# A language-model tower on one core: the differential-attention stage in another order, its weights spread on the chip

### Which function is being tuned?

```python
h = h + ffn_out + bk_scale * (feats_c @ out_w + out_b)      # ends the first layer
y = layernorm(h)
q, k, v = y @ Wq + bq, y @ Wk + bk, y @ Wv + bv             # 24 sub-heads of 8; v has 12 heads of 16
attn = softmax((q * 8 ** -0.5) @ k.T)                       # for each sub-head
attn = attn[:, :, 0] - lambda_full * attn[:, :, 1]
ctx = attn @ v
ctx = ctx * rsqrt(mean(ctx * ctx) + 1e-5) * subln_w * (1 - LAMBDA_INIT)
h = h + ctx @ Wo + bo
h = h + gelu_feed_forward(layernorm(h))                     # six class tokens take experts of their own
```

### What was edited?

The diff acts on five things.

1. The order of the third stage is written anew on TensorE, VectorE, ScalarE and GpSimd, over nine sentences in place of eight. Every `scores` step now stands next to a `scores_T` step that uses the other two pairs of row groups.
2. `with_maxima` (a matmul that copies the queries to PSUM and two that add the turned maxima) becomes `maxima_T`, two transposes; the sum with the queries is a new VectorE instruction, `queries_with_max`. The small steps share banks 6 and 7 in another way, and `vv` has four buffers in place of three.
3. The query and key weights are loaded whole, and GpSimd spreads them in SBUF during the experts stage; the scaling of the weights and the memsets of the stage's buffers move there too.
4. The spectral block is no longer a block of its own: its work is the first work of the attention block. `mix(b)` now comes before `norm(b - 1)`, and the gathers have two pairs of row buffers.
5. The weights of the last stage (5.8 MB) are loaded in ten pieces from the 12th sentence on, in place of two transfers at the start of the stage.

```diff
+                    for t, name in ((wq_in, "wq1"), (wk_in, "wk1"), (self.w_vo, "wvo1"), (self.w_down, "moe0_w2")):
                         pool.dma_start(t[:], ins[name]).then_inc(T["l1_loaded"], 16)
...
-                    for c in range(2):
-                        for t in range(2):
-                            for g in range(4):
-                                pool.dma_start(wk5[:, c, t, g, 0:3 * HS]..., wk1[:, c, t, g])
-                    for s in range(NSUB):
-                        pool.dma_start(wq5[:, :, t, n // 3, HS * (n % 3):HS * (n % 3) + HS], wq1[:, :, at:at + HS])
+                    for c in range(2):
+                        for t in range(2):
+                            for n in range(3):
+                                pool.tensor_copy(wk5[:, c, t, :, HS * n:HS * n + HS], wk1[:, c, t, :, n])
+                    for s in range(NSUB):
+                        last = pool.tensor_scalar(wq5[:, :, t, n // 3, ...], wq1[:, :, at:at + HS], HS ** -0.5, None, ALU.mult)
...
@@ differential_attention, sync
-                sp.dma_start(self.w1[0:DH + 1, 0:5 * 2 * F], ins["a1"])
-                sp.dma_start(self.a2[:], ins["a2"])
+                for c in range(5):
+                    sp.wait_ge(S["mixed"], 12 + 4 * c)
+                    sp.dma_start(self.w1[0:DH + 1, at:at + 2 * F], ins["a1"][:, at:at + 2 * F])
+                    sp.wait_ge(S["mixed"], 14 + 4 * c)
+                    sp.dma_start(self.a2[:, at:at + MT * D], ins["a2"][:, at:at + MT * D])
@@ gpsimd
-                for b in range(B + 7):   # gather(b), rms(b-6), norm(b-1), mix(b)
+                for b in range(B + 8):   # gather(b), rms(b-7), mix(b), norm(b-1)
@@ vector
+                def queries_with_max(x):
+                    v.wait_ge(S["n_ps"], x + 1)
+                    v.wait_ge(S["q_in"], x + 1)
+                    if x:
+                        v.wait_ge(S["qe_in"], x)
+                    v.tensor_tensor(qn[:], ps[6][:, 0:2 * P], qp[x % 2][:], ALU.add).then_inc(S["qn_in"], 1)
@@ tensor
-                    pe.matmul(ps[7][:, 0:2 * P], ident, qp[x % 2][:], start=True, stop=False, skip_group_check=True)
                     for t in range(2):
-                        last = pe.matmul(ps[7][:, P * t:P * t + P], nm[x % 2][:, P * t:P * t + P], ident, start=False, stop=(t == 1), ...)
+                        last = pe.transpose(ps[6][:, P * t:P * t + P], nm[x % 2][:, P * t:P * t + P], ident)
```

More of the change, by code:

```diff
@@ L159, in build, with sb, places @@
             self.yslots = nc.dram_tensor("yslots", (TILES * P, D), F32, kind="Internal").ap()
-            self.S = self.sems(ctx, "dve", "act", "pool", "var", "rstd", "loaded", "w1_loaded", "w2_loaded", "l1_loaded", "slots_in", "cls_loaded", *(f"z_out{q}" for q in range(RING)))
+            self.S = self.sems(ctx, "dve", "act", "pool", "var", "rstd", "loaded", "w1_loaded", "w2_loaded", "l1_loaded", "slots_in0", "slots_in1", "cls_loaded", *(f"z_out{q}" for q in range(RING)))
+            self.own3, self.part4 = sb("own3", [P, 3]), sb("part4", [P, 12])
+            self.lam, self.ljunk = sb("lam", [P, 8]), sb("ljunk", [P, HS])
             self.embed_and_attend()
[L162 to L165, removed]
             self.w_up = sb("w_up", [P, W1])
             self.w_down = sb("w_down", [P, MT * D])
-            self.experts()
             self.a2 = self.shared[:, 0:5 * MT * D]
             self.gates_w = sb("gates_w", [DH, 4 * NCLS])
-            self.differential_attention()
+            with ExitStack() as mid:
+                def sb(name, shape, dt=F32):
+                    return mid.enter_context(nc.sbuf_tensor(name, shape, dt))
+                self.w_q = sb("w_q", [DH + 1, 4 * P])
+                self.w_k = sb("w_k", [DH + 1, 4 * P])
+                self.w_vo = sb("w_vo", [DH + 1, 2 * 2 * D])
+                self.w_sub = sb("w_sub", [DH, 2])
+                self.yT1, self.cxT1 = sb("c_yT", [DH + 1, 2 * P]), sb("c_cxT", [DH + 1, 2 * P])
+                self.vv1 = [sb(f"vv{i}", [P, H1 * 32]) for i in range(4)]
+                self.nm1 = [sb(f"nm{i}", [P, 2 * P]) for i in range(2)]
+                self.vclip, self.state = sb("vclip", [P, B]), sb("state", [P, TILES * 4])
+                self.dcomp, self.turned = ([sb(f"{n}{i}", [P, P]) for i in range(2)] for n in ("dcomp", "turned"))
+                self.fin = [sb(f"fin{i}", [P, B]) for i in range(4)]
+                self.experts()
+                self.differential_attention()
             self.feed_forward()
+    def places(self, t, even, odd, n):
+        v8 = t[:].rearrange("p (u c) -> p u c", c=8)
+        return v8[:, 0:n // 2, even:odd + 5:odd + 4 - even]
     def c(self, name, rows=slice(0, P)):
@@ L855, in _ @@
                 features(B - BATCH)
+                lam, own3, lr = self.lam, self.own3, self.r("lam")
+                i4 = self.c("ident").rearrange("p (g w) -> p g w", w=32)
+                p4 = self.part4[:].rearrange("p (n g) -> p n g", g=4)
+                for n in range(3):
+                    last = v.tensor_reduce(out=p4[:, n], in_=i4[:, :, HS * n:HS * n + HS], op=ALU.add, axis=AX)
+                own(last)
+                for n in range(3):
+                    last = v.tensor_tensor(p4[:, n], p4[:, n], i4[:, :, 24 + n], ALU.add)
+                own(last)
+                own(v.tensor_reduce(out=own3[:], in_=p4, op=ALU.add, axis=AX))
+                for i in range(2):
+                    own(v.tensor_tensor_reduce(out=self.ljunk[:], in0=lr[:, 16 * i:16 * i + 8], in1=lr[:, 16 * i + 8:16 * i + 16],
+                                               scale=1.0, scalar=0.0, op0=ALU.mult, op1=ALU.add, accum_out=lam[:, i:i + 1]))
                 for q in range(RING):
@@ L1099, in experts @@
             coef = sb("coef", [P, TILES * 4])
[L1100 to L1106, removed]
+            state, vclip, places = self.state, self.vclip, self.places
             zt = [sb(f"zt{p}", [P, D]) for p in range(2)]
@@ L1116, in experts @@
                             for p in range(2)))
[L1117 to L1120, removed]
+            wq_in, wk_in = sb("wq_in", [DH + 1, 2 * F]), sb("wk_in", [DH + 1, 4 * P])
             with nc.Block() as block:
@@ new lines, in _ @@
+                    pool.memset(self.w_q[:], 0.0)
+                    done(pool.memset(self.w_k[:], 0.0))
+                    for t in (*self.nm1, *self.vv1):
+                        last = pool.memset(t[:], 0.0)
+                    done(last)
+                    for t in self.vv1:
+                        last = pool.memset(t[:].rearrange("p (n w) -> p n w", w=32)[:, :, HV:HV + 1], 1.0)
+                    done(last)
+                    pool.wait_ge(T["l1_loaded"], 16 * (4 + 2 + 6 + MT))
@@ new lines, in _ @@
+                    for s in range(NSUB):
+                        n, t = s // 2, s % 2
+                        at = spread_column(s)
+                        last = pool.tensor_scalar(wq5[:, :, t, n // 3, HS * (n % 3):HS * (n % 3) + HS], wq1[:, :, at:at + HS], HS ** -0.5, None, ALU.mult)
+                    done(last)
+                    marks = self.w_k[DH:DH + 1, 2 * P:4 * P].rearrange("p (t g w) -> p t g w", t=2, w=32)[:, :, :, 24:27]
+                    done(pool.memset(marks, 1.0))
+                    for c in range(2):
+                        o = self.w_vo[0:DH, 2 * D + c * D:2 * D + c * D + D]
+                        last = pool.tensor_scalar(o, o, self.w_sub[:, c:c + 1], 1.0 - LAMBDA_INIT, ALU.mult, ALU.mult)
@@ L1336, in _ @@
                     down(TILES - 1, 1, more=False)
[L1339 to L1386, removed]
@@ L1547, in queries_below_max @@
                 def queries_below_max(x):
-                    act.wait_ge(S["n_ps"], x + 1)
-                    alone(qe[x % 2], ps[7][:, 0:2 * P]).then_inc(S["qe_in"], 1)
+                    act.wait_ge(S["qn_in"], x + 1)
+                    alone(qe[x % 2], qn[:]).then_inc(S["qe_in"], 1)
                 def k_evac(x):
@@ new lines, in _ @@
+                for b in range(B + 8):
+                    if valid(b - 5):
+                        exps(b - 5, 2)
+                    if valid(b - 6):
+                        context_evac(b - 6)
+                    if valid(b - 5):
+                        exps(b - 5, 3)
+                    if valid(b - 2):
+                        make_y(b - 2)
+                    if valid(b - 3):
+                        v_evac(b - 3)
+                    if valid(b - 4):
+                        queries_below_max(b - 4)
+                    if valid(b - 2):
+                        yT_evac(b - 2)
+                    if valid(b - 4):
+                        exps(b - 4, 0)
+                    if valid(b):
+                        fT_evac(b)
@@ L1591, in _ @@
+                    if valid(b - 2):
+                        q_evac(b - 2)
+                    if valid(b - 7):
+                        cxT_evac(b - 7)
+                    if valid(b - 2):
+                        k_alone(b - 2)
             @block.vector
@@ L1615, in _ @@
```

(165 more changed lines are left out.)

280 lines of the change are left out of this document (88 added, 192 removed).

### What does the profiler show before the change?

One profiled execution on the slowest core, in us unless ns is written; L12 is line 12 of the kernel. 1 busy time (PEld: TensorE's weight loads), 2 busy tenths in 40 slices (PEclk: granted clock), 3 DMA queues, 4 the chain that ended last, 5 costly groups with the idle time before them and its releaser, 6 DMA issues. The chain is left out here.

```text
span 3423.2 us, 99102 instructions
## 1 busy us (share of the span) xinstructions
PE 3200.1 (93%) x35492; PEld 2506.7 (73%) x35493; DVE 1987.2 (58%) x6033; ACT 1536.0 (45%) x4954; POOL 1135.3 (33%) x1503
## 2 busy tenths in 40 slices
PE   3999999999999999958899999689999999988998
PEld 2888888888888888747788888556666666645667
DVE  2666666666666666545544444337777777753332
ACT  1444444444444444412333333236777777752222
POOL 1223333333333333256600000037666666630000
PEclk9999999999999999979999999769999999989999
DMA  6000000000000000056511111110000000001000
GB/s 131 8 11 18 18 18 18 18 18 18 17 17 18 18 18 18 13 112 37 47 41 40 41 40 41 35 70 22 17 18 18 18 18 18 18 3 17 22 19 20
DMA packets 88238, 96.65 MB, mean 28 GB/s; under 512 B 25294, under 2 KB 80352, under 8 KB 87391
## 3 DMA queue, kind: packets, MB, share of 16 engines
q0 software_dynamic: 21600, 36.28, 6.6%
q1 hardware_dynamic: 66272, 55.42, 5.9%
HBM read 56.97 MB, written 33.82 MB: 27 GB/s over the span
## 5 line engine op out<-in xcount | busy, mean ns | idle before, releaser
L1204 ACT ACTIVATE hT<-bank,wb 128x128 f32<-128x128 f32 x816 | 225.8, 375 | 461.5 <-ACTq L1200 461.5
L1633 DVE TENSOR_REDUCE nm<-bank 128x3 f32<-128x384 f32 x512 | 261.5, 553 | 138.1 <-PE bank L1772 138.1
L1454 POOL DMA_INDIRECT yrow<-yslots,yrows x128 | 140.5, 1098 | 539.4 <-POOLq L1339 498.7
L1314 PE MATMUL bank<-shared,hT 128*128 x1632 | 301.5, 335 | 1.6 <-issue 1.0
L106 POOL TENSOR_TENSOR ln_ve<-ln_mv,consts 128x1 f32<-128x1 f32 x192 | 36.1, 188 | 775.0 <-POOLq L105 775.0
L1314 PEld LDWEIGHTS bank<-shared,hT 128*128 128x128 f32 x1632 | 261.5, 190 | 18.8 <-issue 3.7
L485 ACT ACTIVATE shared<-bank,nmax 128x128 f32<-128x128 f32 x768 | 269.5, 398 | 3.1 <-ACTq L482 2.5
L1510 ACT ACTIVATE ex<-bank 128x384 f32<-128x384 f32 x512 | 224.0, 495 | 77.9 <-PE bank L1784 77.9
L1772 PE MATMUL bank<-ke,qp 32*128 32x384 f32 x1024 | 241.6, 547 | 8.7 <-DVE nm L1633 1.3
L1784 PE MATMUL bank<-shared,kp 32*128 32x384 f32 x1024 | 239.2, 542 | 0.8 <-ACT ex L1510 0.8
L1297 PE MATMUL bank<-zT,wb 128*128 128x128 f32 x1632 | 214.2, 282 | 9.4 <-PEq L1291 6.1
(11 more groups left out here) (332 smaller groups left out, 7471.9 us busy)
## 6 DMA issues: line engine op xcount, KB each, us to landing
zt<-zslots SPq DMA_DIRECT2D x136, 96.0 KB, 1.9
yslots<-yt SPq DMA_DIRECT2D x136, 96.0 KB, 1.6
out<-ob SPq DMA_DIRECT2D x16, 366.0 KB
shared<-in_moe_w SPq DMA_DIRECT2D x1, 4608.0 KB, 15.4
moe_w<-in_a SPq DMA_DIRECT2D x1, 2910.0 KB
shared<-in_a SPq DMA_DIRECT2D x1, 2880.0 KB
moe_w<-in_moe_w SPq DMA_DIRECT2D x2, 1152.0 KB
zslots<-zrow,slot_ids POOLq DMA_INDIRECT x128, 2.4
```

The costliest lines, as they stand in the source:

```text
L1204: last = act.activation(hT[p][:, P * m:P * m + P], ps[2 * p + i][:, P * k:P * k + P], ACT.Gelu_apprx_tanh, bias=wb[p][:, F + HF + m:F + HF ...
L1314: last = pe.matmul(ps[4 + p][:, 0:D], hT[p][:, P * m:P * m + P], w2[:, bass.ds(e * (MT * D) + m * D, D)], start=(m == 0), stop=(m == MT - 1))
L1633: v.tensor_reduce(out=nm[x % 2][:, at:at + 3], in_=ps[i][:, 0:N3].rearrange("p (n j) -> p n j", j=P), op=ALU.max, axis=AX, negate=True).th ...
```

### How fast was the old version?

| what | value |
|---|---|
| time, median of 3 | 3424.23 us (3423.35 to 3427.08) |
| the profiled execution, its own time | 3424.99 us |
| its span | 3423.2 us |
| PE / DVE / ACT / POOL busy over the span | 93% / 58% / 45% / 33% |
| differential attention | from 2200 to about 3050 us of the span |
| one sentence there in steady state (2556.36 to 2568.69) | 12.33 us |
| busy from 2500 to 2600 us: PE, DVE, ACT, POOL | 99.08, 73.20, 71.69, 67.29 us |
| 2150 to 2250 us (end of experts, start of attention): PE busy, granted clock | 54.67 us, 0.70 |
| 2250 to 2280 us: PE busy, granted clock | 28.91 us, 0.50 |

### What happened to the run time?

The edit saved 4.0% of the run time.

The kernel after takes 3288.34 us (median; 3285.27 to 3289.37), against 3424.64 us before: a ratio of 0.9602 with a 95% interval of 0.9591 to 0.9614, or 136 us less. The forecast was 3298 us.

What follows compares the result with a forecast made beforehand. The prediction took TensorE as the limit of the third stage, at 12.33 us a sentence. Savings of 68 + 28 + 35 - 5 = 126 us gave 3298 us, between 3262 and 3342 us.

Steps and rivals of the forecast that it cites:

- Score groups in pairs: Third stage, TensorE: all four meetings of a sentence become doubles of score groups, saving about 0.9 us a sentence.
- Maxima turned by transposes and summed on VectorE: Third stage: two plain transposes, with the sum moved to VectorE, save about 0.5 of 0.75 us a sentence.
- Waits between the engines: Third stage: the VectorE loop with TensorE and ScalarE's late masked queries add 0.3 us of waits a sentence.
- a period of 11.2 us: Third stage: a sentence takes 10.9 us plus 0.3 us of waits, in place of 12.33 us.
- what the late weights cost: Third stage: last stage's weights come later, out of the first gather's way; the forecast named no cost for this.
- the 68 us of the forecast: Third stage: 1.13 us saved in each of some 60 sentences, 68 us in all.
- The small weight transfers: Second stage: they slow the tiles for 200 us; loading two matrices whole and spreading on GpSimd returns about 28 us.
- The start of the stage: Third stage's start: spectral block alongside and weights later give 15 us, and six first sentences 20 us more.
- The ninth sentence in flight: End of the third stage: one more sentence in flight costs about 5 us.
- The rival: Third stage: the longer VectorE chain raises the period to 13.7 us, kernel 3454 us; chance of slower 0.03.

### Why was the prediction right, and where one step missed?

The time fell by 136 us (ratio 0.9602), and the forecast was 126 us less, with 3262 to 3342 us as its range. The main cause of the outcome is that TensorE needs less time for each sentence of the third stage: the score matmuls run in pairs of groups, and the maxima take a shorter step. An undisturbed sentence fell from 12.33 to 10.64 us, and the last 56 sentences gave 66.8 us. Two smaller causes, each shown alone, gave about 31 us apiece.

- **Score groups in pairs, said to save 0.9 us a sentence.** Right. With one pair put apart again in the kernel after, a sentence took 11.56 us, 0.92 more than 10.64, and the kernel 31 us more; 0.83 of the 0.92 are the score groups and their neighbours. (The forecast took 0.91 us for one such step alone, which is the length of the row; up to the next step it is 0.85.) The Trainium skill, in TensorEngine Tiling (Array Packing), section Key Properties, says that different tiles can execute loads and matmuls in parallel. The traces agree: two score steps, on four row groups, took 0.86 us together, and one step on two row groups took 0.84 us alone.
- **Maxima turned by transposes and summed on VectorE, said to save 0.5 us.** Right in size, with two terms off that cancel. The step itself fell from 0.97 to 0.28 us, where the forecast had counted 0.75 for it before. With the sum put back on TensorE the sentence took 11.11 us, 0.47 more than 10.64, because a wait behind the step shrank by 0.22 us. The kernel took 17 us more, but much of that lies in the first sentences, where the clock rose later.
- **Waits between the engines, said to cost 0.3 us, for a period of 11.2 us.** The wait is there: the double of score groups that needs the masked queries takes 1.21 us in place of 0.86, 0.35 more. **The period is the step that missed.** It was 10.64 us, not 11.2, since the two parts measured (0.92 and 0.47) leave 0.30 us that the forecast had not counted. The timelines show where some of it lies: steps that now follow each other without score groups between them stand closer. The value projection went from 0.76 to 0.66 us up to the next step, the output projection from 0.76 to 0.65, the context transposes from 0.49 to 0.32. No run took this part by itself.
- **The other half of that miss: what the late weights cost.** The forecast moved the last stage's 5.8 MB out of the first gathers' way, and gave no price to the place where they went. In the kernel after the sentences 12 to 32 took 11.64 us each. With the ten transfers left out the kernel took 32 us less, and with all of them there, but the gathers issued one sentence ahead, about 30 us less. So late gathers held GpSimd, and GpSimd held TensorE. The same move in the kernel before cost nothing at that place (12.36 us a sentence). There GpSimd had other work or waits for 8.5 us between the issue of a gather and its first use, and in the kernel after only for 4.9 us: it no longer waits 2.3 us for VectorE, and `norm`, 1.4 us, now stands behind the use (`mix`). Whether the shorter period or this order did more, no run shows. The two halves cancelled, and that the sum came within 10 us of the outcome is luck in that part. 56 sentences at 1.69 us would be 95 us; 66.8 us came, beside the 68 us of the forecast.
- **The small weight transfers, said to cost 28 us.** Right: with the weights spread on the chip alone the kernel before took 31 us less (ratio 0.9905). The stretch with 128 matmuls in 20 us had 158.
- **The start of the stage, said to give 15 us and 20 us.** Right. Sentence 0 came 16.3 us earlier. Of that, 8.9 us are the spectral block, which no longer stands before the first gather (from the last down projection to that gather 16.6 us before, 7.8 us after); the rest is the gather's landing. This split is read from the two traces, and no run takes the block alone. The next seven sentences gained 34.4 us, of which the shorter period is 7 times 1.69, or 11.8 us, and the rest, 22.6 us, the late weights. With these late alone the kernel before took 32 us less, 23 of them in the same seven sentences. A part of these comes through the clock. Before, TensorE was busy 15 of the 50 us from 2200 us and 0.50 was granted (1.2 GHz) until beyond 2280; in the kernel after it was busy 46.5 of the same 50 us with 0.84 granted on average, and 1.00 (2.4 GHz) from 2250 on.
- **The ninth sentence in flight, said to cost 5 us at the end.** Measured 4.8 us (the lead falls from 145.1 us at the last sentence to 140.3 us at the end). From the last sentence's `add_spectral` to the end it takes 406.8 to 410.3 us in the five kernels with nine sentences in flight, and 403.2 to 405.4 us in the three with eight.
- **The rival, a longer loop through VectorE that makes a sentence 13.7 us long.** It did not come. The loop costs the 0.35 us above and, together with GpSimd, some 0.2 us more in the sentences after the 32nd. VectorE was busy 88 of 100 us.

What stays open in part: why most sentences after the 32nd keep 10.83 us in the kernel after (10.89 on the mean), when the same instructions run at 10.64 without the late transfers, and with the gathers ahead. The rows show what sets the longer period. GpSimd waits for no other engine and its own instructions fill the 10.83 us; its two scalings take 2.19 us a sentence in place of 1.82. VectorE waits 0.27 us for GpSimd, its maxima come later, and one score group on TensorE, which needs the bank that they free, starts 0.18 us later. A late gather is not needed for it: with the gathers ahead, one stop of 2.11 us on GpSimd was followed by eight sentences of 10.81 to 10.95 us, with no gather late. So it looks as if the pipeline has two rhythms, and one delay of GpSimd can move it from the first to the second. Why it doesn't come back, no run isolates.

### What carries over to other kernels?

When the bottleneck of a pipeline gets a shorter list of work, look at what the next engine's list was hiding: here a gather's landing cost nothing with 8.5 us between its issue and its use, and about 30 us in all with 4.9 us. A large load that is moved out of one rush falls into another place, and that place needs a price by the new period, not the old. Issue a gather one turn ahead as soon as a second buffer is there; the buffer alone does not hide the landing.

### What did the runs show of the hardware?

GpSimd's 128x192 scaling takes 0.77 us alone and 1.30 us when this VectorE instruction from SBUF to SBUF runs as it starts. Two rows of the kernel after:

```profile
2562.15 0.65 DVE L1639 TENSOR_SCALAR ex<-ex 128x768 f32<-128x768 f32 x1 [0.33 <-ACT ex L1492]
...
2562.32 1.30 POOL L1447 TENSOR_SCALAR yrow<-yrow,mixw 128x192 f32<-128x192 f32 x1
```

VectorE ends at 2562.80, and GpSimd is 0.53 us longer than alone: nearly the 0.48 us of overlap. From 2320 to 2840 us this VectorE instruction runs at the start of 39 scalings; their median is 1.27 us, for a median overlap of 0.45. By the Trainium skill, SBUF — State Buffer, section SBUF: two separate sides, the two engines share one port pair as an exclusive lock when VectorE works in a 2-port mode or with two inputs from SBUF, and the loser fully blocks. These rows agree in the times; the mode of the VectorE instruction they don't show. With GpSimd at 85 of 100 us, such half microseconds are part of what a sentence costs.

Forty transfers of 6 to 9 KB, in small strided runs, slowed the tiles of the experts for about 200 us, to 116 to 143 matmuls in 20 us in place of 159, at a DMA share of 0.56 to 0.70; the same weights as two transfers and 36 GpSimd instructions took some 8 us of GpSimd (1.86 us for the 12 of the keys, 5.79 us for the 24 of the queries), at a time when it had nothing else to do.
